# Edge-attention stage of a four-layer graph network: 64-row score matmuls, mixing by tile and another order at the end

### What does this kernel compute?

```python
def _L3_gnn_ref(input, adj, W, a):
    ALPHA = 0.2
    THRESHOLD = 0.5
    NEG_INF = -9000000000000000.0
    h = jnp.matmul(input, W)
    C = W.shape[0]
    a_src = a[:C, 0]
    a_dst = a[C:, 0]
    s_src = jnp.matmul(h, a_src)
    s_dst = jnp.matmul(h, a_dst)
    e = jax.nn.leaky_relu(s_src[:, :, None] + s_dst[:, None, :], negative_slope=ALPHA)
    mask = adj > THRESHOLD
    attention = jax.nn.softmax(jnp.where(mask[None, :, :], e, NEG_INF), axis=2)
    h_prime = jnp.matmul(attention, h)
    return jax.nn.elu(h_prime)
...
    x = _layernorm(x + _L2_gnn_ref(x, adj, L2_gnn_intervention_value, L2_gnn_W1, L2_gnn_b1, L2_gnn_W2, L2_gnn_b2, 0), axis=-1)
    x = _layernorm(x + _L3_gnn_ref(x, adj, L3_gnn_W, L3_gnn_a), axis=-1)
    return x
```

### What was edited?

The destination scores and the values are made by 64-row matmuls, one per node half, and x is turned in two halves that ScalarE and VectorE copy. The first two shifts are made by ScalarE with one Prelu each, and GpSimd makes the other six. Values are copied after the first raise, both halves by ScalarE. Mixing is issued for each tile; five groups of tiles (pairs, and the last two tiles singly) are turned back. The last two tiles are transposed together, their PSUM copies shared by VectorE and ScalarE, and they are finished singly: VectorE reads the mixture from PSUM twice, once cut at zero. Tiles 4 to 7 share one variance, root, scaling and store.

```diff
-    EDGE_PIECES = [(0, NT // 2), (NT // 2, NT - 2), (NT - 2, NT)]
+    GROUPS = [(0, 2), (2, 4), (4, 6), (6, 7), (7, 8)]
+    EDGE_PIECES = [(0, 4), (4, 6), (6, 7), (7, 8)]
     NORMS = [(0, NT)] + ORDER_PIECES + [(0, NT)] + EDGE_PIECES
+    LAST = (4, NT)
...
-            for n, (first, end) in enumerate(EDGE_PIECES):
+            stores = 0
+            for n, (first, end) in enumerate([EDGE_PIECES[0], LAST]):
                 sync.wait_ge(normed, AFTER_EDGES + n + 1)
                 for half in range(2):
-                    sync.dma_start(out[at(0, half, HALF)].rearrange("(t p) c -> p t c", p=P)[:, first // 2:end // 2],
-                                   half_view(x_cur)[:, first // 2:end // 2, half, :]).then_inc(stored, 16)
-            sync.wait_ge(stored, 32 * len(EDGE_PIECES))
+                    own = slice((first + 1 - half) // 2, (end + 1 - half) // 2)
+                    if own.start < own.stop:
+                        sync.dma_start(out[at(0, half, HALF)].rearrange("(t p) c -> p t c", p=P)[:, own],
+                                       half_view(x_cur)[:, own, half, :]).then_inc(stored, 16)
+                        stores += 1
...
+            def turn_x4():
+                for p in range(2):
+                    bank, full = take_bank("x4", p)
+                    if p == 0:
+                        keep_warm(bank, WARM_PASSING)
+                        pe.wait_ge(normed, AFTER_PASSING + 1)
+                    for t in range(2):
+                        last = pe.transpose(bank[:, at(0, t, P)], x_cur[:, 4 * p + 2 * t:4 * p + 2 * t + 2, :].rearrange("p a c -> p (a c)"),
+                                            k["ident"][:, :])
+                    last.then_inc(full, 1)
+
             def edge_values():
-                taken(pe, "x4")
-                pe.wait_ge(edge_w_in, 2)
+                pe.wait_ge(edge_w_in, 1)
                 places = [take_bank("dst", half) for half in range(2)]
-                for half, (bank, full) in enumerate(places):
-                    pe.matmul(bank, dst_w[:, half, :], x_pairs[:, :], start=True, stop=True).then_inc(full, 1)
+                for p in range(2):
+                    taken(pe, "x4", p)
+                    own = at(0, p, QUARTER)
+                    for half, (bank, full) in enumerate(places):
+                        last = pe.matmul(bank[:, own], dst_w[rows(half), :], x_pairs[rows(half), own], start=True, stop=True)
+                        if p == 1:
+                            last.then_inc(full, 1)
...
-                        last = pe.matmul(bank[:, at(0, t, C + 1)], x_pairs[:, at(0, t, P)], values_w[:, half, :],
+                        last = pe.matmul(bank[:, at(0, t, C + 1)], x_pairs[rows(half), at(0, t, P)], values_w[rows(half), :],
...
-            def mixing(Q):
-                for i in (2 * Q, 2 * Q + 1):
-                    for g in range(2):
-                        taken(pe, "tile", i, g)
-                if Q == 0:
+            def mixing(i):
+                Q = edge_group(i)
+                first, end = GROUPS[Q]
+                for g in range(2):
+                    taken(pe, "tile", i, g)
+                if i == 0:
                     for half in range(2):
                         taken(pe, "nat", half)
-                bank, full = take_bank("mix", Q)
+                if i == first:
+                    mix_banks[Q] = take_bank("mix", Q)
+                bank, full = mix_banks[Q]
                 for t in range(NT):
-                    last = pe.matmul(bank[rows(t % 2), 0:QUARTER], nat[:, slot(t), :], quarter_row(Q, t // TPH)[:, t % TPH, :],
-                                     start=t < 2, stop=t >= NT - 2)
-                last.then_inc(full, 1)
+                    last = pe.matmul(bank[rows(t % 2), at(0, i - first, P)], nat[:, slot(t), :],
+                                     quarter_row(i // 2, t // TPH)[:, t % TPH, at(0, i % 2, P)], start=t < 2, stop=t >= NT - 2)
+                if i == end - 1:
...
-            turn_pairs(("x4",), x_cur, normed, AFTER_PASSING + 1, WARM_PASSING)
+            turn_x4()
             edge_values()
-            for j in range(NT + 2):
-                if j < NT:
-                    turn_tile(j)
-                if 2 <= j <= NT and j % 2 == 0:
-                    mixing(j // 2 - 1)
-                if 3 <= j and j % 2 == 1:
+            for j in range(NT - 2):
+                turn_tile(j)
+                if j:
+                    mixing(j - 1)
+                if j in (3, 5):
                     back(j // 2 - 1)
+            mixing(5)
+            turn_tile(6)
+            turn_tile(7)
+            mixing(6)
+            back(2)
+            mixing(7)
+            back(3)
+            back(4)
...
+            def take_last_back(Q):
+
+                i = GROUPS[Q][0]
+                own = slice(i, i + 1)
+                dve.wait_ge(row_in, Q + 1)
+                bank, free = filled(dve, "back", Q)
+                dve.tensor_scalar(elu[:, i, :], bank[:, 0:C], row_inv[:, own], 0.0, ALU.mult, ALU.min).then_inc(negative, 1)
+                dve.tensor_scalar(attended[:, i, :], bank[:, 0:C], row_inv[:, own], None, ALU.mult).then_inc(free, 1)
...
-                dve.scalar_tensor_tensor(out=elu[:, own, :], in0=attended[:, own, :], scalar=0.0, in1=elu[:, own, :],
-                                         op0=ALU.max, op1=ALU.add).then_inc(elu_sum, 1)
+                dve.scalar_tensor_tensor(out=elu[:, own, :], in0=elu[:, own, :], scalar=-1.0, in1=attended[:, own, :],
+                                         op0=ALU.add, op1=ALU.max).then_inc(elu_sum, 1)
                 dve.wait_ge(elu_sum, n + 1)
                 place = x_cur[:, own, :]
-                dve.scalar_tensor_tensor(out=place, in0=elu[:, own, :], scalar=-1.0, in1=place,
-                                         op0=ALU.add, op1=ALU.add).then_inc(x_sum, 1)
+                dve.tensor_tensor(place, place, elu[:, own, :], ALU.add).then_inc(x_sum, 1)
...
+            bank, free = filled(dve, "x4", 1)
+            dve.tensor_copy(x_pairs[:, QUARTER:HALF], bank[:, 0:QUARTER]).then_inc(free, 1)
             bank, free = filled(dve, "dst", 0)
             dve.tensor_copy(dst[:, 0:HALF], bank).then_inc(free, 1)
-            bank, free = filled(dve, "nat", 0)
-            parts = bank[:, 0:TPH * (C + 1)].rearrange("p (t c) -> p t c", t=TPH)
-            dve.tensor_copy(half_view(nat)[:, :, 0, :], parts[:, :, 0:C]).then_inc(free, 1)
-            for j in range(-3, NT):
+            maximum(0)
+            maximum(1)
+            maximum(2)
+            for j in range(6):
                 if j + 3 < NT:
                     maximum(j + 3)
-                if 0 <= j < NT:
-                    take_tile(j, 0)
-                    take_tile(j, 1)
-                if 3 <= j < NT - 1 and j % 2 == 1:
+                take_tile(j, 0)
+                take_tile(j, 1)
+                if j in (3, 5):
                     take_back(j // 2 - 1)
-
+            take_tile(6, 0)
+            invert(2)
+            invert(3)
+            take_tile(7, 0)
+            invert(4)
             finish(0)
             centre(AFTER_EDGES)
-            take_back(NT // 2 - 2)
+            bank, free = filled(dve, "back", 2)
+            own = slice(*GROUPS[2])
+            dve.wait_ge(row_in, 3)
+            dve.tensor_tensor(attended[:, own, :], bank[:, 0:P].rearrange("p (t c) -> p t c", t=2),
+                              row_inv[:, own].unsqueeze(2).broadcast_to([P, 2, C]), ALU.mult).then_inc(free, 1)
             variance(AFTER_EDGES)
+            scale(AFTER_EDGES)
+            take_last_back(3)
             finish(1)
-            scale(AFTER_EDGES)
             centre(AFTER_EDGES + 1)
-            variance(AFTER_EDGES + 1)
-            take_back(NT // 2 - 1)
-            scale(AFTER_EDGES + 1)
+            take_last_back(4)
             finish(2)
-            norm(AFTER_EDGES + 2)
+            centre(AFTER_EDGES + 2)
+            finish(3)
+            centre(AFTER_EDGES + 3)
+            own = slice(*LAST)
+            dve.wait_ge(squared, AFTER_EDGES + 4)
+            dve.tensor_reduce(var[:, own], squares[:, own, :], AX.X, ALU.add).then_inc(varied, 1)
+            dve.wait_ge(rooted, AFTER_EDGES + 2)
+            dve.tensor_tensor(x_cur[:, own, :], x_cur[:, own, :], rows_of(std[:, own]), ALU.mult).then_inc(normed, 1)
...
+            def shift(i):
+
+                act.wait_ge(max_in, i + 1)
+                act.activation(neg_max[:, i:i + 1], neg_dst[:, i:i + 1], ACT.Prelu, scale=LEAK_EDGES,
+                               bias=fifth_src[:, i:i + 1], alpha=1.0 / LEAK_EDGES).then_inc(first_shift_in, 1)
+
             def exponent(i):
                 act.wait_ge(raised, i + 1)
-                act.wait_ge(shift_in, i + 1)
+                if i < 2:
+                    act.wait_ge(first_shift_in, i + 1)
+                else:
+                    act.wait_ge(shift_in, i - 1)
...
+            def take_tile(i, g):
```

(147 more changed lines are left out.)

22 lines of the change are left out of this document (15 added, 7 removed).

### What did one profiled run look like?

How to read it: one execution, slowest core, us unless ns; L and a number is a source line. 1 busy time by engine, 2 the same in 40 slices (tenths; PEclk the granted TensorE clock), 3 DMA queues, 4 the chain that set the end, 5 groups by cost and what they waited for, 6 DMA issues and landing times. The chain is left out here.

```text
span 424.8 us, 7531 instructions; the slowest of 8 cores (422.3 to 424.8 us)
## 1 busy us (share of the span) xinstructions
PE 372.4 (88%) x2927; PEld 241.4 (57%) x2927; DVE 282.2 (66%) x437; ACT 231.9 (55%) x441; POOL 188.4 (44%) x116
## 2 busy tenths in 40 slices
PE   5769999999999999999988978978999478896880
PEld 5337667666676666766757535843353256644660
DVE  2498889897898888988962189451157732245954
ACT  3267876868768687687783539721012021126843
POOL 1366565564565555655630066019332891005300
PEclk9899999999999999999999989989999879998796
DMA  7910000000000000000000000044000000000001
GB/s 179 307 27 9 2 2 2 0 3 0 2 2 1 3 0 2 2 1 3 0 2 2 2 0 0 2 77 73 2 0 0 0 2 0 2 2 1 0 2 25
DMA packets 15140, 7.83 MB, mean 18 GB/s; under 512 B 12994, under 2 KB 14082, under 8 KB 15106
## 3 DMA queue, kind: packets, MB, share of 16 engines
q1 hardware_dynamic: 15106, 7.35, 7.5%
HBM read 7.09 MB, written 0.26 MB: 17 GB/s over the span
## 5 line engine op out<-in xcount | busy, mean ns | idle before, releaser
L771 POOL TENSOR_SCALAR st_floor_l<-st_tiles 128x1024 bf16<-128x1024 f32 x36 | 130.7, 3631 | 109.0 <-DVE st_tiles L534 109.0
L666 ACT ACTIVATE st_tiles<-st_tiles,st_neg_max 128x1024 f32<-128x1024 f32 x72 | 82.7, 1149 | 50.5 <-DVE st_neg_max L547 50.5
L534 DVE TENSOR_TENSOR st_tiles<-st_S,graph 128x1024 f32<-128x1024 f32 x72 | 85.4, 1219 | 30.4 <-PE st_S L378 30.4
L388 PEld LDWEIGHTS st_turn<-ident,st_tiles 128*128 128x128 f32 x576 | 61.9, 141 | 36.3 <-ACT st_tiles L666 34.5
L388 PE MATMUL st_turn<-ident,st_tiles 128*128 128x128 f32 x576 | 74.0, 279 | 7.4 <-ACT st_tiles L666 5.4
L673 ACT ACTIVATE turned<-st_turn 128x512 f32<-128x512 f32 x144 | 74.3, 600 | 8.6 <-PE st_turn L388 8.6
L378 PE MATMUL st_S<-st_keys,st_queries 64*128 64x512 f32 x256 | 64.9, 626 | 3.6 <-DVE st_tiles L534 3.6
L420 PEld LDWEIGHTS st_mix<-turned,x_cur 128*64 128x64 f32 x1024 | 55.9, 137 | 13.4 <-ACT turned L673 7.3
L420 PE MATMUL st_mix<-turned,x_cur 128*64 128x128 f32 x1024 | 62.6, 275 | 0.0
L547 DVE CUSTOM_DVE_ANT_0 st_tiles<-st_tiles,st_floor_e 128x1024 f32<-128x1024 f32 x36 | 43.9, 1220 | 0.1
L547 DVE CUSTOM_DVE_ANT_0 st_tiles<-st_tiles,st_floor_l 128x1024 f32<-128x1024 f32 x36 | 43.8, 1218 | 0.0
(11 more groups left out here) (195 smaller groups left out, 437.1 us busy)
## 6 DMA issues: line engine op xcount, KB each, us to landing
graph<-in_adj SPq DMA_DIRECT2D x8, 512.0 KB, 10.6
la_w<-in_L_gnn_weight SPq DMA_DIRECT2D x4, 256.0 KB, 5.7
head_w<-in_L_gnn_Wh SPq DMA_DIRECT2D x2, 256.0 KB, 5.3
turned<-in_L_gnn_weight SPq DMA_DIRECT2D x2, 256.0 KB, 6.1
x_cur<-in_x SPq DMA_DIRECT2D x2, 128.0 KB, 4.0
st_out_w<-in_L_gnn_W_out SPq DMA_DIRECT2D x1, 256.0 KB, 13.3
out<-x_cur SPq DMA_DIRECT2D x2, 64.0 KB, 1.7
out<-x_cur SPq DMA_DIRECT2D x4, 32.0 KB, 1.5
```

The lines of the kernel that those rows point to most:

```text
L388: last = pe.transpose(bank[:, at(0, j, P)], tiles[:, t % RING, at(0, g * TPH + j, P)], k["ident"][:, :])
L534: dve.tensor_tensor(tiles[:, t % RING, :], S[:, side, :], k["graph"][:, i, :], ALU.mult).then_inc(taken[side], 1)
L666: act.activation(tiles[:, t % RING, :], tiles[:, t % RING, :], ACT.Exp, bias=neg_max[:, u % 4, i:i + 1], scale=-1.0, accum_out=row_sum[:, ...
L771: pool.tensor_scalar(floor_l[:, p % 2, :], tiles[:, late(p) % RING, :], 0.0, NEG_HEADS, ALU.is_equal, ALU.mult).then_inc(floor_l_in, 1)
```

### What were the times without the change?

| | before |
|---|---|
| median of 3 runs | 426.18 us (lowest 425.33) |
| the profiled execution's own time | 426.53 us |
| its span, slowest core (all cores 422.3 to 424.8) | 424.8 us |
| TensorE busy / VectorE / ScalarE / GpSimd | 372.4 / 282.2 / 231.9 / 188.4 us |
| 379.6 to 385.3 us: TensorE / VectorE / ScalarE busy | 5.05 / 2.21 / 1.71 us |
| 385.3 to 395 | 6.06 / 6.45 / 7.81 us, granted clock 0.76 |
| 395 to 405 | 8.52 / 8.28 / 7.13 us, granted clock 0.89 |
| 405 to 412 | 5.50 / 3.91 / 4.56 us, granted clock 1.00 |
| 412 to 424.8 | 2.61 / 6.89 / 3.82 us, granted clock 0.72 |

### What did the forecast say?

The prediction saw the edge stage bound by a latency chain, then ScalarE alternating with VectorE, then short dependent instructions. Savings of 2.8 + 0.2 + 2.0 = 5.0 us gave 421.2 us, range 418.3 to 424.0.

### Faster or slower?

Faster: a run takes 1.1% less time than it did.

The kernel with the change takes 421.74 us (median), the kernel before 426.73 us in the same comparison. The ratio is 0.9891 with a 95% interval of 0.986 to 0.9922, that is about 4.7 us less (3.3 to 6.0). The profiled execution's slowest core spans 419.0 us against 424.8.

The account below looks back on a forecast made before the run.

Parts of the forecast that it names:

- The start: Edge stage up to ScalarE's second exponential: earlier first maximum and less ScalarE idling, minus added ScalarE work, save about 2.8 us net.
- The middle: Tile loop of the edge stage, up to the last exponential: mixing per tile takes off another 0.2 us.
- TensorE stays under ScalarE: Tile loop: 16 mixing matmuls a tile take 1.0 us, about half a pair's time, so TensorE needs less time than ScalarE.
- ScalarE as the limit of the tile loop: Tile loop: ScalarE needs 1.14 + 1.15 + 0.19 us a tile and two mix copies, with TensorE staying under it.
- The end: Last exponential to last scaling, 14.0 us: joint turning, two-engine eviction and common root save about 3, about 1 returns; net 2.
- The case for a slower kernel: Edge stage: weight loads bind per-tile mixing (4 us in all), VectorE's queued single-tile steps cost 3 more: 428 us; slower 0.01.

### Why was the prediction right, and where one step was not?

The prediction was 421.2 us (418.3 to 424.0) and the kernel took 421.74 us, about 4.7 us less than before (ratio 0.9891). Its direction and size were right, but that the sum came out so near is in part luck: its term for the tile loop, 0.2 us, hid a loss and a gain of nearly three microseconds each.

The main cause of the gain is an earlier start of the edge stage together with mixing by tile, which lets that start reach the end. The exponential of the second tile starts 3.0 us earlier after the copy of the turned x (8.97 us, not 12.01). With that start alone the kernel gained only 0.5 us in the stage (44.25 to 43.77) and 0.2% in time (ratio 0.9977, 0.9963 to 0.9992), since a mixing at half clock gave 2.6 us back. With mixing by pair put back in the changed kernel, the stage took 42.28 us and not 39.08, so 3.2 of the 5.2 us gained there were lost. What mixing by tile gives alone in the kernel before was not run. The second cause is the end of the stage, 2.1 us shorter.

- **The start, forecast at 2.8 us net: right, measured 3.0.** The argument was that full-height matmuls, the copy of the values and GpSimd's slow first subtraction stood ahead. With full-height matmuls put back the second exponential came 0.8 us later; with all shifts put back on GpSimd, and the second raise ahead of the first exponential, 1.0 us later. The remaining 1.2 us or so (3.0 - 0.8 - 1.0, if the parts add) belong to the halved turn of x and the maximum that no longer waits for the values' copy; that is argued, as these two were not undone. The first maximum came 2.04 us earlier where 2.3 was forecast. The score matmuls take 1.1 us where "about 1" was forecast. By the Trainium skill's page "TensorEngine Tiling (Array Packing)", section Overview, operands of 64 rows or fewer allow up to twice the speed; the measured factor here was 2.0/1.1 = 1.8.

- **The middle, forecast at 0.2 us: the number came true by luck, the reasoning did not.** The step that failed is "TensorE stays under ScalarE", with mixing by tile costed as neutral because 16 matmuls of 128 columns take 1.0 us, about half of a pair's (1.95 us, measured); no row stood behind the 0.2 us. It took TensorE's speed from a stretch at full clock, and it took no notice of what ScalarE waits for: the mixture of a finished pair. With mixing by pair put back in the changed kernel, the stretch from the second exponential to the end of the last grew from 15.66 to 18.51 us. So two effects of nearly three microseconds each cancelled (2.6 and 2.85 us). One is a loss the forecast never saw: with the earlier start and mixing by pair, TensorE has waits of 2.4 and 1.1 us between the first three tiles, after which the granted clock was 0.50 (1.2 GHz) from 392 to 398 us; the first pair's mixing then took 3.68 us, not 1.95, and ScalarE stood for 3.57 us until it was done. In the kernel before, the half clock fell on the first two turns instead (1.97 and 1.60 us), and the first mixing took 1.95 us on seven of eight cores. The other is a gain the forecast had put at nothing: by tile, tile 0 is mixed already ahead of the turn of tile 2, in what is a wait of TensorE when pairs are mixed, less is left to do when tile 2 is turned, and ScalarE waited 1.60 us for the first mixture and not for the second. Even so a low stretch stayed in the changed kernel, 0.57 on average from 391 to 395 us. That it is the clock was shown by filler matmuls (128x512, results unused) in TensorE's waits: with them the new start alone went back from 18.51 to 15.84 us, and the changed kernel from 15.66 to 14.20, to 419.2 us in all. The Trainium skill's page "TensorE: Matmul & The Clock Gate", section on the HAM clock gate, says that the throttled level is the resting state and activity releases it; the traces agree, with 0.50 granted behind the waits and 1.00 where fillers stood in them.

- **ScalarE as the limit of the tile loop: right with mixing by tile, once the clock is full.** With the fillers in, TensorE is shown busy 9.9 of 10 us and ScalarE 8.7 (of these ten the last two lie behind its last exponential), but ScalarE waits for nothing from the second exponential to the end of the last, and taking its wait of 1.6 us away shortened the loop by 1.46 us. The busy share of TensorE would have named the wrong engine. Two readings of the forecast were off without entering its sum: a tile takes ScalarE 2.17 us from one exponential's start to the next (388.87 and 391.04 us), not 2.5, since the rows that were added up overlap; and its rows came from the one core of eight on which the middle took 16.84 us, not 15.89.

- **The end, forecast at 2 us net: right.** From the last exponential to the last scaling it is 11.87 us, not 13.97, and the store takes 0.20 us more: 1.9 net. That a common square root for four tiles and the shared eviction of tiles 6 and 7 give it, and how much each, was not tested: this cause is argued, not shown. One part was seen: with the earlier tiles mixed by pair, tiles 4 and 5 whole ahead of the turn of tile 6, this end was 0.33 us longer.

- **The case for a slower kernel did not come.** It held that mixing by tile is bound by weight loads at 1.5 us a tile. At full clock a tile's mixing took 1.09 us with its weight loads, near the 1.0 us that the same matmuls of the attention stage had said (0.061 us each, 16 of them). Nor was the end longer than before with the single-tile steps of VectorE in it.

### What carries over to other kernels?

Before moving work earlier, ask at which TensorE clock the work behind it will run. Here, after waits of TensorE, the half clock slid onto a matmul group that another engine was waiting for, and ate 2.6 of the 3.0 us gained. Splitting that group, or filling the waits with matmuls whose results nobody reads (two fillers gave 1.5 us), protected the gain. When parts of a change are costed one by one, check at least one pair together: the start alone was worth 0.5 us in the stage and the mixing by tile 3.2 us of the changed kernel's stage, though the traces suggested 3.0 and nothing.

### What did the runs show of the hardware?

- Tiny GpSimd instructions (128x1) took 2.17 to 2.20 us and 1.25 us while VectorE ran maxima of 1.22 us back to back, and 0.29 us once these had stopped; the slow first one outlasted the end of one maximum and ended only with the next. The maxima read the mask and the scores, both from SBUF. The Trainium skill's page "SBUF — State Buffer", section "SBUF: two separate sides", states that such an operation and a GpSimd one that reads SBUF exclude each other for a whole instruction; the ends of the rows agree. The next maximum began (384.58 us) while a GpSimd instruction that had started at 383.69 stood unfinished until 385.89, though it takes 0.29 us alone. No run varied the maxima themselves, so that they are the cause is argued from these ends.
- ScalarE's Prelu on 128x1, with the scale and bias folded in, took 0.28 us, and replaced three GpSimd instructions.
